# Attention over a graph: where the next head's queries are loaded, and who issues each group's transfers

### What does this kernel compute?

```python
q, k, v = ((x @ W).reshape(8, 1354, 256) for W in (Wq, Wk, Wv))
a = einsum('hnd,hmd->hnm', q, k) * 256 ** -0.5
a = a + adj + adj
mask = adj == 0.0
a = softmax(where(mask, -1000000.0, a), axis=-1)
a = where(mask, 0.0, a)
out = einsum('hnm,hmd->hnd', a, v).transpose(1, 0, 2).reshape(1354, 2048)
return layernorm(x + out @ Wout)
```

### What was edited?

In the loop over tiles, SyncE's load of the next head's queries moves from tile 8, behind the transfers of the fourth group, to tile 7, ahead of them. Of each group's 16 transfers, SyncE now issues 8 and GpSimd 8; the semaphore counts change accordingly.

```diff
-SHUFFLE = 12 * 16
-SHUFFLE_LAST = 4 * 16
+SHUFFLE = 8 * 16
+SHUFFLE_LAST = 8 * 16
...
-                for a in range(3):
+                for a in range(2):
                     w = min(WIDE[j], COLS[j] - a * WIDE[j])
                     for q in range(4):
                         nb = len(range(q, BLOCKS, 4))
...
+                if t == 7 and h < H - 1:
+                    sp.wait_ge(q_ready, TILES * (h + 1))
+                    sp.dma_start(qraw[:, :, 0:N], qscr[:, :, (h + 1) * N:(h + 2) * N]).then_inc(q_loaded, 16)
                 if s == TOGETHER[j] - 1:
                     sp.wait_ge(blocked, i + 1)
                     shuffle(GROUPS * h + j)
...
-                    if t == 8:
-                        sp.wait_ge(q_ready, TILES * (h + 1))
-                        sp.dma_start(qraw[:, :, 0:N], qscr[:, :, (h + 1) * N:(h + 2) * N]).then_inc(q_loaded, 16)
...
-                w = min(WIDE[j], COLS[j] - 3 * WIDE[j])
-                for q in range(4):
-                    nb = len(range(q, BLOCKS, 4))
-                    pool.dma_start(dst[SQ * q:SQ * q + SQ, 0:nb, 3 * WIDE[j]:3 * WIDE[j] + w],
-                                   src[3 * SQ:P, q:BLOCKS:4, 0:w]).then_inc(moved_last[g % 2], 16)
+                for a in (2, 3):
+                    w = min(WIDE[j], COLS[j] - a * WIDE[j])
+                    for q in range(4):
+                        nb = len(range(q, BLOCKS, 4))
+                        pool.dma_start(dst[SQ * q:SQ * q + SQ, 0:nb, a * WIDE[j]:a * WIDE[j] + w],
+                                       src[SQ * a:SQ * a + SQ, q:BLOCKS:4, 0:w]).then_inc(moved_last[g % 2], 16)
```

### What did one profiled run look like?

One profiled execution on the slowest core, in us unless ns is written; L12 is line 12 of the kernel. 1 busy time (PEld: TensorE's weight loads), 2 busy tenths in 40 slices (PEclk: granted clock), 3 DMA queues, 4 the chain that ended last, 5 costly groups with the idle time before them and its releaser, 6 DMA issues.

```text
span 1062.5 us, 14541 instructions
## 1 busy us (share of the span) xinstructions
PE 947.7 (89%) x5588; PEld 861.0 (81%) x5588; DVE 599.1 (56%) x822; ACT 512.5 (48%) x557; POOL 307.2 (29%) x394
## 2 busy tenths in 40 slices
PE   7999996767979997999899989979997999899865
PEld 6999974645978997899789888978997899789855
DVE  6212323035766676666667756666676666666743
ACT  4333321345555555555466546455565565465520
POOL 0000000114523531362336134523532361336100
PEclk9999998788999998999899989989998999899966
DMA  8459987638887785969686977787795979667641
GB/s 290 209 209 319 319 277 269 262 134 230 199 230 154 206 203 175 198 192 207 182 238 153 245 176 191 207 225 161 211 202 171 216 180 224 171 171 158 157 69 52
DMA packets 222073, 213.58 MB, mean 201 GB/s; under 512 B 178802, under 2 KB 197792, under 8 KB 218602
## 3 DMA queue, kind: packets, MB, share of 16 engines
q1 hardware_dynamic: 214836, 199.53, 67.1%
q0 software_dynamic: 7168, 13.13, 6.1%
HBM read 110.70 MB, written 42.29 MB: 144 GB/s over the span
## 4 chain that ended last, share of the span: by engine, by line
PE 59%; DMA 13%; SPq 10%; DVE 7%; issue 5%; ACT 3%; POOL 2%; DVEq 0%; POOLq 0%; ACTq 0%
PE ps L864 24%; PE ps L843 23%; SPq L360 7%; DMA qraw<-q_spill 6%; PE ps L877 5%; PE ps L817 5%; DMA edge<-in_adj 5%; SPq L292 2%; PE ps L828 2%; DMA v_spill<-v_out 2%; DVE absent L646 1%; DVE edge L649 1%; DVE pt_lo L702 1%; ACT pt_hi L570 1%; POOL q_hi L443 1%
## 5 line engine op out<-in xcount | busy, mean ns | idle before, releaser
L552 ACT ACTIVATE prob<-prob,nmin 128x1354 f32<-128x1354 f32 x88 | 125.8, 1430 | 283.5 <-DVE nmin L672 283.5
L864 PE MATMUL ps<-pt_hi,v_hi 128*128 128x256 f32 (+3 forms) x880 | 255.4, 290 | 3.9 <-DVE pt_lo L702 3.8
L864 PE MATMUL ps<-pt_hi,v_lo 128*128 128x256 f32 (+3 forms) x880 | 255.0, 290 | 0.0
L864 PE MATMUL ps<-pt_lo,v_hi 128*128 128x256 f32 (+3 forms) x880 | 254.9, 290 | 0.0
L843 PE MATMUL ps<-k_hi,q_hi 128*128 128x512 f32 x528 | 204.4, 387 | 54.8 <-POOL q_lo L446 46.8
L843 PE MATMUL ps<-k_lo,q_hi 128*128 128x512 f32 x528 | 202.1, 383 | 0.0
L843 PE MATMUL ps<-k_hi,q_lo 128*128 128x512 f32 x528 | 200.1, 379 | 0.0
L864 PEld LDWEIGHTS ps<-pt_hi,v_hi 128*128 128x128 f32 (+1 forms) x880 | 167.8, 191 | 4.6 <-issue 4.6
L864 PEld LDWEIGHTS ps<-pt_lo,v_hi 128*128 128x128 f32 (+1 forms) x880 | 167.8, 191 | 0.0
L864 PEld LDWEIGHTS ps<-pt_hi,v_lo 128*128 128x128 f32 (+1 forms) x880 | 167.5, 190 | 0.0
L843 PEld LDWEIGHTS ps<-k_hi,q_hi 128*128 128x128 f32 x528 | 104.3, 198 | 75.5 <-POOL q_lo L446 51.0
(11 more groups left out here) (82 smaller groups left out, 1213.5 us busy)
## 6 DMA issues: line engine op xcount, KB each, us to landing
edge<-e_spill SPq DMA_DIRECT2D x85, 677.0 KB, 7.1
pt_lo<-turned SPq DMA_DIRECT2D x288, 88.0 KB, 3.2
kraw<-k_spill SPq DMA_DIRECT2D x8, 1354.0 KB, 6.2
qraw<-q_spill SPq DMA_DIRECT2D x8, 1354.0 KB, 8.5
v_spill<-v_out SPq DMA_DIRECT2D x10, 1024.0 KB, 4.6
vraw<-v_spill SPq DMA_DIRECT2D x8, 1280.0 KB
pt_lo<-turned SPq DMA_DIRECT2D x72, 132.0 KB, 3.9
pt_lo<-turned POOLq DMA_DIRECT2D x96, 88.0 KB, 3.7
```

Source lines behind the costliest of these rows:

```text
L552: nc.scalar.activation(prob[b][:, 0:N], prob[b][:, 0:N], ACT.Exp, bias=nmin[:, b:b + 1], scale=-1.0, accum_out=dsum[:, b:b + 1]).then_inc( ...
L864: last = nc.tensor.matmul(o_ps[:, d, 0:c], v2[a][0:rows, k, d * P:(d + 1) * P], p, start=k == 0 and n == 0, stop=k == TILES - 1 and n == 2)
```

### What were the times without the change?

| | |
|---|---|
| Median of three executions | 1064.25 us (1059.97 to 1065.36) |
| Profiled execution | 1064.26 us, span 1062.5 us |
| Mean granted TensorE clock | 0.945 of full speed |
| Granted clock, 520 to 600 us | 1.00 in every stretch read |
| Granted clock, 510 to 515 and 515 to 520 us | 0.66 in each |
| TensorE matmul (PE) | 947.7 us busy, 89% of the span |
| VectorE (DVE) | 599.1 us, 56% |
| ScalarE (ACT) | 512.5 us, 48% |
| GpSimd (POOL) | 307.2 us, 29% |
| Transfers issued by GpSimd (L486) | 160, mean 624 ns each to issue |
| DMA queue fed by SyncE | 214836 packets, 199.53 MB, 67.1% of 16 engines' span |
| DMA queue fed by GpSimd | 7168 packets, 13.13 MB, 6.1% |

### Did it help?

Run time went down by 3.7%.

The changed kernel takes 1023.28 us, median of four executions (1019.73 to 1029.52), against 1063.97 us (1059.97 to 1065.36, also four) before: a ratio of 0.963, with a 95% interval of 0.9575 to 0.9684. That is 41 us less, where 36 were forecast; 1023 lies within 1012 to 1048.

A forecast was written before the change was run, and what follows sets the result against it. The kernel was taken as bound by TensorE, with one hole per head. Closing the holes (36 us) and the clock (13 us) put 49 us at stake; 49 - 9 - 4 = 36 us, so 1028 us, between 1012 and 1048.

The forecast's parts named there:

- The wait at each head change: TensorE at head changes: seven waits for split queries, about 5.2 us each, 36 us together, would close wholly.
- The slow scores behind the wait: First scores after the wait take 5.56 us against 3.73 because the clock has dropped: 1.8 us per head, 13 us gained.
- The landing of the load: Next head's query load, waiting only for the old queries' last split at about 490 us, should land near 500.
- A new wait for the low half of the attention product: At head changes, scores would end before the product's low half is ready: 1.3 us per head, 9 us lost.
- The delay of tile 7's scores by GpSimd's added issues: Four added issues at 0.62 us push a GpSimd split back 2.5 us: 0.6 us per head, 4 us lost.
- SyncE's shorter list is no gain by itself: SyncE's issuing: fewer transfers in its list gain nothing by themselves, as nothing else waits for it.
- The rival: Query load delays the fourth group's transfers, cancelling the gain; GpSimd's delay adds 18 us: 1082 us; slower given 0.06.

### Why was the prediction right?

**The cause.** The time fell because SyncE now loads the next head's queries ahead of the fourth group's transfers: with the load alone moved the kernel took 1020.6 us, ratio 0.9613 (0.9591 to 0.9634), as much of a gain as with the whole change, 1023.3 us and 0.963 (0.9575 to 0.9684). With the eight-and-eight division of the transfers alone it took 1053.2 us, ratio 0.9924 (0.9899 to 0.995). The two do not add up: both shorten the same wait, and with the load ahead the division added nothing that could be measured.

**The wait at each head change, forecast to close: right.** It was read as seven waits of TensorE for split queries of about 5.2 us, 36 us. The trace has 37.8 us in seven waits before and none after.

**The slow scores behind the wait, forecast to give 13 us: right, and for the reason given.** The forecast took 1.8 us per head, from 17 of the 18 matmuls of one set; whole sets behind the wait took 5.5 to 6.7 us against 3.73, a mean of 2.0 more, and TensorE's matmul time fell by 14.1 us. With the wait left in place and filled with unused matmuls, the kernel took 13.7 us less than before, and one such set 3.97 us instead of 5.71. In the kernel before, at that head change, the granted clock fell from 1.00 to 0.50 (from 2.4 to 1.2 GHz) while TensorE sat idle, and stood at 0.50 over the first half of the set; it was 1.00 with the wait filled and 1.00 from head to head in the changed kernel. The Trainium skill, in "TensorE: Matmul & The Clock Gate", Part 1: The HAM clock gate, says that "the default state is throttled, and activity releases the throttle"; the filled wait agrees, with 13.7 us.

**The landing of the load, put near 500 us, 7 us after the fourth group's buffer came free: too early, without consequence.** The load is issued as soon as the old queries are split, as forecast, in the head change read 2.6 us before the buffer comes free. But it took a median of 12.9 us to land instead of 8.5; the group's transfers now move in the same stretch, though that they are the reason was not tried apart. There it landed 12 us after the buffer came free, was split 3 us before TensorE wanted it, and so cost nothing.

**A new wait for the low half of the attention product, forecast at 1.3 us per head, 9 us: right.** It came at each of the seven head changes, 1.4 to 1.9 us long, 10.5 us together. It is what the head change is now bound by: the head's last scores release VectorE, which does the minimum, three key splits and a transpose before ScalarE and VectorE can split the product.

**The delay of tile 7's scores by GpSimd's added issues, forecast at 0.6 us per head, 4 us: the mechanism was there, the size was not.** It came to 0.1 us per head: tile 7's set of scores took 3.81 to 3.83 us in every head instead of 3.73. The step that failed is the sum of the issues: four times 0.62 us was added to a list whose four issues had been spread over 3.3 us by a gap of 0.8; the eight took 4.9 us, so the list grew by 1.7 us and not by 2.5. In one head read, the split was done at 461.1, just as TensorE came to those scores at 461.2, and their first matmul took 0.50 us; with the load alone moved it was done 1.7 us ahead, and that matmul took 0.40.

**"SyncE's shorter list is no gain by itself": right once the load is ahead of the list.** With the load ahead, eight or twelve issues by SyncE make no difference that was measured. With the load behind, the list does stand before it, and shortening it gave 8 us by the ratio of 0.9924 (10 by the medians). The Trainium skill, in "Trainium Kernel Development and Optimization", Key Constraints, says that issuing from several engines saves only the issue time, as all transfers share the same 16 DMA engines; the queues agree: the two together took 76.2% of the engines' span with the load alone moved (70.0 and 6.2) and 76.5% with the whole change (61.5 and 15.0).

**The rival, that the load would push the fourth group's transfers back until nothing was won: its first half is true.** SyncE's list behind the load stretched to 11.9 to 13.6 us for eight transfers, from 9.9 to 11.2 for twelve before. But ScalarE, which reads the group next, never waited for a group's transfers between 300 and 960 us, and over the whole execution once, for 2.2 us (1.6 before). With the load alone moved, and all twelve issues behind it, the gain was the same.

The forecast of 36 us became 40.8 in the two traces (41 by the medians) so: the wait gave 1.8 us more than forecast and the clock 1.1 more, the delay by GpSimd's issues, put at 4, all but vanished, and the waits for the low half and for queries in the first head took 1.2 and 0.9 more. The range held for the reasons forecast; that the misses nearly balanced, but for GpSimd's 4 us, is luck.

### What carries over to other kernels?

When a load waits for nothing but its place in an issue queue, compare the event that frees its own buffer with the event that the transfers ahead of it wait for; if its own comes first, move it ahead, and check that what now stands behind it still lands in time. An idle time of TensorE is worth more than its length where the granted clock drops behind it, here 5.4 us and another 2.0 us per head; the share for the clock can be measured by filling the wait with matmuls. A mean over several waits can hide two kinds, so read them one by one. Two changes made together should be timed apart: here one carried all of it.

### What did the runs show of the hardware?

SyncE's issuing was held up behind the load of the queries (1354 KB). With the load ahead of them, the eight issues of the fourth group took 11.9 to 13.6 us over the seven head changes, and with the load behind them 7.4 to 8.1; twelve took 13.2 to 14.9 against 9.9 to 11.2. So the two lists end nearly together behind the load, and the four issues left out save little there. The hold-up shows in single issues, up to 5.19 us long (4.68 with the load alone moved) where the median is 0.63. A load ahead is not the only thing that can do it: in the kernel with the wait filled, one list of twelve took 13.60 us without one. GpSimd's eight issues in the same stretch took 4.92 us, and those for the group before 4.93.

VectorE was busy longer with more transfers issued by GpSimd: with the load moved, 603.9 us with eight issues per group against 596.7 with four, and with the load left behind, 607.8 against 599.1. Some of it is in the smallest operations, as in this row of the kernel after:

```profile
L681 DVE SCALAR_TENSOR_TENSOR den<-eabs,nabs,dsum 128x1 f32<-128x1 f32 x88 | 24.1, 274 | 27.3 <-ACT eabs L555 27.3
```

The same row of the kernel with the load alone moved:

```profile
L680 DVE SCALAR_TENSOR_TENSOR den<-eabs,nabs,dsum 128x1 f32<-128x1 f32 x88 | 20.2, 230 | 27.3 <-ACT eabs L554 27.3
```

A mean of 274 ns against 230 for the same work. The medians are 221 and 220, so it is a part of the 88 instructions that take longer, and not all of them. What slows them was not tried, and the runs do not separate the times of these two kernels (1019.7 to 1029.5 us against 1019.9 to 1021.9).
